# Four heads to a group in weighing the values, layer ends computed by channel, a two-pass gate product, and a new order of all engines

### What is the reference?

```python
# x: (16, 256, 128); every core computes 2 sequences of 256 tokens
x = L0_attn_y
xn = layernorm(x)
# layer 0: 16 heads of 64, all float32
q, k, v = (split_heads(xn @ W.T + b) for W, b in ((Wq, bq), (Wk, bk), (Wv, bv)))
s = softmax(q @ k.T / 8) @ v                        # per head, 256 x 256
s = merge_heads(s) @ Wo.T + bo                      # 1024 -> 128
g = silu(relu(xn @ w1 + b1) @ w2 + b2)              # 128 -> 512 -> 128
x = x + s * g
# layer 1: 16 heads of 8, weights binarized (alpha * sign(W))
xn = layernorm(x)
s = binlinear(attention(binlinear(xn, Wq, Wk, Wv)), Wp) + bp
h = layernorm(gelu(xn @ ternary(W_fc).T)) * ln_w + ln_b      # 512 wide
g = silu(h @ ternary(W_proj).T)                     # entries of W_proj: -1, 0, 1
x = x + s * g
```

### What was edited?

- The values of four heads are weighed in one bank, in two halves of 32 channels each ("pv" has 8 groups in place of 16); "wd", "r", "iv", "rc" and "ac" go by four heads too, and Wo is laid out for it.
- "o", "y" and "z" are computed by channel (weights stationary, tokens moving). The value bias stands in two extra columns of the attention output, ln_b in two extra columns of the normalized gate input, and biases are then per-partition scalars. "ob", "gb" and "pre" go away. The update is transposed back to tokens ("ut").
- The gate product of layer 1 is two fp32r passes (high and low part of the input); ln_w is multiplied into the input by GpSimd ("hw") in place of the weights.
- All orders are new, without the 23 filler products; 18 warm-up products stand ahead of the first transposition and 3 behind it, where 12 and 3 stood.

```diff
 TENSOR_ORDER = """
-warm0@ warm1@ warm2@ warm3@ warm4@ warm5@ warm6@ warm7@ warm8@ warm9@ warm10@ warm11@ x0@0 warm12@ warm13@ warm14@
-qk0_1@1 qk0_0@2 v0_0@3 qk0_2@4 qk0_3@5 sc0_0@67 sc0_1@01 v0_1@3 x1@2 ob0@4 qk0_4@6 qk0_5@1 sc0_2@30 pt1@5 r0_1@4 pt0@7
...
-x3@2*2 sx2_2@3640 pw2_0@5 h3_0@7 q3_0@1 k3_0@2 pw2_1@5 h3_1@0 q3_1@3 k3_1@6 sx2_3@1257 ab2_0@0 pw2_2@4*4 ss3_0@6102
-w3@7 pw2_3@4 ss3_1@3521 sh3_0@7*3 ht3_1@0 ht3_0@6 ab2_1@4 ss3_2@5103 z3@6 at2@2 sx3_0@4730 sh3_1@5 y2@2 sh3_2@6
-ss3_3@4135 sx3_1@2067*1 pw3_0@4*1 sx3_2@1605 sh3_3@2 pw3_1@3 sx3_3@7452 ab3_0@6*1 pw3_2@1 pw3_3@3*1 ab3_1@0*3 at3@7*4
-y3@4*3
+warm0@ warm1@ warm2@ warm3@ warm4@ warm5@ warm6@ warm7@ warm8@ warm9@ warm10@ warm11@ warm12@ warm13@ warm14@ warm15@
+warm16@ warm17@ x0@0 warm18@ warm19@ warm20@ qk0_1@1 qk0_0@2 qk0_3@3 v0_0@4 qk0_2@5 sc0_1@67 sc0_0@01 qk0_4@2 f0_1@4
...
+sx2_0@6507 sh2_3@4 pw2_1@1 ss2_2@3647 x3@2 pw2_0@0 sx2_3@1574 k3_0@2 ab2_0@0 q3_0@6 q3_1@4 w3@3 sh2_2@5 h3_1@1 h3_0@2
+k3_1@0 pw2_3@6 sx2_2@3475 ss3_1@2061 ss3_0@0724 pw2_2@5 sh3_1@1 ss3_3@3647 ab2_1@5 sx3_1@0137 sh3_0@6 at2@2 ss3_2@3574
+pw3_1@0 sx3_0@6127 sh3_3@3 y2@0 sx3_3@1473 sh3_2@2 pw3_0@5 sx3_2@6421 ut2@0 ht3_1@3 pw3_3@7 ht3_0@6 pw3_2@0 ab3_0@4
+ab3_1@2 z3@1 at3@5 y3@7 ut3@3
...
+        return f"{'pv' if h < FIRST1 else 'pw'}{item_of(h)}_{h % HEADS // GROUP}"
...
+                        pool.wait_ge(*made(f"r{(at - RW) // GROUPS}_{(at - RW) % GROUPS}"))
+                    pool.wait_ge(*done(f"iv{i}_{g}"))
+                    pool.tensor_tensor(inv_wide[:, at % RW],
+                                       row_inv[:, i * HEADS + GROUP * g:i * HEADS + GROUP * (g + 1), :]
+                                       .rearrange("p h (t a) -> p t h a", a=1).broadcast_to([P, TILES, GROUP, ROWS]),
+                                       ones[:, 0:ROWS].rearrange("p (t h d) -> p t h d", t=1, h=1)
+                                       .broadcast_to([P, TILES, GROUP, ROWS]), ALU.mult)\
...
-                elif kind == "pre":
-                    i = n[0]
...
-                    pool.tensor_tensor(x_rows[:, seq_of(i)], x_rows[:, seq_of(i)], bias_part[:, :, :], ALU.add)\
-                        .then_inc(step_sems["pre", "pool"], 1)
+                elif kind == "hw":
+                    i, t = n
+                    pool.wait_ge(loaded["lnw"], 16)
+                    pool.wait_ge(*done(f"hn{i}_{t}"))
+                    pool.tensor_tensor(gelu[seq_of(i)][:, t, :], gelu[seq_of(i)][:, t, :], lnw_rows[:, :], ALU.mult)\
...
+                elif kind == "bvc":
+                    pool.wait_ge(loaded["qkw0"], 16)
+                    pool.tensor_copy(attn_t[:, :, :, TOKENS:TOKENS + 2],
+                                     bv_e.rearrange("p (s e a) -> p s e a", s=1, a=1).broadcast_to([P, SEQS, ETILES, 2]))\
...
-            def transposed_inverses(name, i, p):
-                pe.wait_ge(*done(f"wd{i}_{p}"))
+            def transposed_inverses(name, i, g):
...
-                    last = pe.transpose(to[:, t * P:(t + 1) * P], inv_wide[:, (i * PAIRS + p) % RW, t, :], ident[:, :])
-                return last
...
+            def weighed_values0(name, i, g):
...
                     pe.wait_ge(*freed(f"v{i}_{part}"))
                 to, = room(name)
-                for kt in range(TILES):
-                    for k in range(2):
-                        h = 2 * p + k
-                        last = pe.matmul(to[k * DH0:(k + 1) * DH0, 0:TOKENS], v_rows[:, i, kt, h * DH0:(h + 1) * DH0],
-                                         probs_t[:, (i * HEADS + h) % RT, kt, :],
-                                         start=(kt == 0), stop=(kt == TILES - 1))
+                for a in range(DH0 // ROWS):
+                    for kt in range(TILES):
+                        for k, h in enumerate(heads):
+                            c = h * DH0 + a * ROWS
+                            last = pe.matmul(to[k * ROWS:(k + 1) * ROWS, a * TOKENS:(a + 1) * TOKENS],
+                                             v_rows[:, i, kt, c:c + ROWS], probs_t[:, (i * HEADS + h) % RT, kt, :],
+                                             start=(kt == 0), stop=(kt == TILES - 1))
                 return last
...
                         pe.wait_ge(*freed(f"f{i}_{n}"))
+                    to, = room(name)
+                    for c in range(CHUNKS):
+                        last = pe.matmul(to[:, 0:TOKENS], w2_sb[:, c, :], hid_t[:, c, :], start=(c == 0), stop=(c == CHUNKS - 1))
+                    return last
+                pe.wait_ge(*done("tern1"))
+                pe.wait_ge(step_sems["lnb", "pool"], 2)
+                for t in range(TILES):
+                    pe.wait_ge(*freed(f"ht{i}_{t}"))
+                to, = room(name)
+                for c in range(CHUNKS):
+                    pe.matmul(to[:, 0:TOKENS + 2], proj_t[:, c, :], hn_high[:, c, :], start=(c == 0), stop=False)
+                    last = pe.matmul(to[:, 0:TOKENS + 2], proj_t[:, c, :], hn_low[:, c, :], start=False, stop=(c == CHUNKS - 1))
+                return last
+            def attention_output0(name, i, half):
+                pe.wait_ge(loaded["wo"], 16)
+                pe.wait_ge(*done("bvc0"))
+                tiles = range(half * (ETILES // 2), (half + 1) * (ETILES // 2))
+                for g in range(tiles[0] // 2, tiles[-1] // 2 + 1):
+                    pe.wait_ge(*freed(f"pv{i}_{g}"))
+                if half == 0:
+                    to, = room(f"o{i}_1")
                 else:
-                    pe.wait_ge(*done("projw0"))
-                    for t in range(TILES):
-                        pe.wait_ge(*freed(f"ht{i}_{t}"))
+                    to = psum[:, banks_of[f"o{i}_1"][0]]
+                for e in tiles:
+                    last = pe.matmul(to[:, 0:TOKENS + 2], wo_t[:, e, :], attn_t[:, i, e, :], start=(e == 0), stop=(e == ETILES - 1))
+                return last
+            def update_by_token(name, i):
+                pe.wait_ge(*freed(f"o{i}_1" if i < SEQS else f"y{i}"))
                 to, = room(name)
                 for t in range(TILES):
-                    for c in range(CHUNKS):
-                        h = hid_t[:, c, t * P:(t + 1) * P] if i < SEQS else hn_t[:, t, c * P:(c + 1) * P]
-                        last = pe.matmul(to[:, t * D:(t + 1) * D], h, (w2_sb if i < SEQS else proj_tw)[:, c, :],
-                                         start=(c == 0), stop=(c == CHUNKS - 1))
-                return last
-            def attention_output0(name, i, t):
-                pe.wait_ge(loaded["wo"], 16)
-                for p in range(PAIRS):
-                    pe.wait_ge(*freed(f"pv{i}_{p}"))
-                to, = room(name)
-                for p in range(PAIRS):
-                    last = pe.matmul(to[:, 0:D], attn_t[:, i, p, t * P:(t + 1) * P], wo_t[:, p, :],
-                                     start=(p == 0), stop=(p == PAIRS - 1))
...
                 to, = room(name)
-                for t in range(TILES):
-                    last = pe.matmul(to[:, t * D:(t + 1) * D], attn1_t[:, t * P:(t + 1) * P], wp_t[:, :],
-                                     start=True, stop=True)
-                return last
+                return pe.matmul(to[:, 0:TOKENS], wp_t[:, :], attn1_t[:, :], start=True, stop=True)
...
-            def output_bias_product(name, _):
-                pe.wait_ge(loaded["wo"], 16)
-                pe.wait_ge(loaded["qkw0"], 16)
-                to, = room(name)
-                for p in range(PAIRS):
-                    last = pe.matmul(to[:, 0:D], bv_e[:, p:p + 1].broadcast_to([P, P]), wo_t[:, p, :],
-                                     start=(p == 0), stop=(p == PAIRS - 1))
-                return last
...
-            def gate_bias_product(name, _):
...
+                elif kind == "hh":
...
+                    src, _ = taken(act, f"ht{i}_{t}")
+                    act.activation(hn_high[:, :, t * P:(t + 1) * P], src.rearrange("p (c k) -> p c k", c=CHUNKS), ACT.Copy)\
+                        .then_inc(step_sems["hh", "act"], 1)
+                elif kind == "zr":
+                    i = n[0]
+                    room_for_gate(act, i)
+                    src, free = taken(act, f"z{i}")
+                    act.activation(z_half[:, :], src[:, 0:TOKENS], ACT.Identity, bias=(half_b2 if i < SEQS else half_b3)[:, 0:1],
...
                 elif kind == "ac":
...
+                    src, free = taken(dve, f"pv{i}_{g}")
+                    dve.tensor_tensor(attn_t[:, i, 2 * g:2 * g + 2, 0:TOKENS], src.rearrange("p (a q) -> p a q", a=2),
+                                      inv_cols[:, g % 2, :].rearrange("p (a q) -> p a q", a=1).broadcast_to([P, 2, TOKENS]),
+                                      ALU.mult).then_inc(free, 1)
...
+                elif kind == "hl":
...
+                        dve.wait_ge(*made(*(f"qk{k}_{p}" for k in ITEMS0 for p in range(PAIRS))))
+                    src, free = taken(dve, f"ht{i}_{t}")
+                    part = slice(t * P, (t + 1) * P)
```

(120 more changed lines are left out.)

215 lines of the change are left out of this document (97 added, 118 removed).

### What does the profiler show before the change?

One profiled execution on the slowest core, in us unless ns is written; L12 is line 12 of the kernel. 1 busy time (PEld: TensorE's weight loads), 2 busy tenths in 40 slices (PEclk: granted clock), 3 DMA queues, 4 the chain that ended last, 5 costly groups with the idle time before them and its releaser, 6 DMA issues.

```text
span 154.1 us, 4673 instructions; the slowest of 8 cores (150.4 to 154.1 us)
## 1 busy us (share of the span) xinstructions
PE 137.7 (89%) x1230; PEld 111.6 (72%) x1230; DVE 116.3 (75%) x285; ACT 101.3 (66%) x279; POOL 44.1 (29%) x59
## 2 busy tenths in 40 slices
PE   4736999999999999998999999999989788988981
PEld 4735989788778869997978885668966656754571
DVE  1245787999979576599999979988886979986312
ACT  3253669998959674196989999521486955369520
POOL 6255103010131420013098606200033994003000
PEclk9965599999999999999999999999999999999997
DMA  3999930000000000000000000000000000010000
GB/s 51 217 334 290 270 109 2 0 0 4 0 4 4 0 4 0 0 6 4 0 4 0 0 0 9 0 4 0 0 6 0 0 4 0 0 38 4 4 0 34
DMA packets 2904, 5.43 MB, mean 35 GB/s; under 512 B 320, under 2 KB 1344, under 8 KB 2880
## 3 DMA queue, kind: packets, MB, share of 16 engines
q1 hardware_dynamic: 2448, 4.06, 9.2%
q10 hardware_dynamic: 432, 1.07, 2.5%
HBM read 4.87 MB, written 0.26 MB: 33 GB/s over the span
## 4 chain that ended last, share of the span: by engine, by line
PE 77%; DMA 7%; issue 6%; DVE 5%; ACT 3%; SPq 1%; POOL 0%; DVEq 0%; ACTq 0%; POOLq 0%
PE psum L480 10%; PE psum L461 10%; PE psum L450 8%; DMA x_rows<-y 7%; PE psum L416 5%; PE psum L526 5%; PE psum L516 5%; PE psum L417 4%; PE psum L418 4%; PE psum L610 4%; PE psum L676 3%; PE psum L468 3%; PE psum L597 2%; PE psum L577 2%; PE psum L587 2%
## 5 line engine op out<-in xcount | busy, mean ns | idle before, releaser
L781 ACT ACTIVATE probs<-psum,neg_max 128x256 f32<-128x256 f32 x64 | 30.0, 495 | 7.5 <-DVE neg_max L1008 5.4
L1008 DVE TENSOR_REDUCE neg_max<-psum 128x2 f32<-128x512 f32 x32 | 20.8, 682 | 2.1 <-PE psum L450 1.9
L787 ACT ACTIVATE probs_t<-psum 128x512 f32<-128x512 f32 x32 | 16.6, 604 | 8.0 <-PE psum L597 6.4
L1020 DVE TENSOR_REDUCE max_wide<-psum 128x2 f32<-128x512 f32 x32 | 19.9, 682 | 1.2 <-PE psum L577 1.2
L369 POOL TENSOR_TENSOR inv_wide<-row_inv,ones 128x256 f32<-128x256 f32 x16 | 9.7, 615 | 37.6 <-DVE row_inv L1027 37.6
L461 PE MATMUL psum<-ident,probs 128*128 128x128 f32 x128 | 18.6, 277 | 0.7 <-ACT probs L781 0.3
L461 PEld LDWEIGHTS psum<-ident,probs 128*128 128x128 f32 x128 | 14.2, 140 | 4.0 <-issue 3.0
L480 PE MATMUL psum<-probs_t,v_rows 128*64 128x256 f32 x128 | 15.8, 386 | 0.0
L781 ACT ACTIVATION_READ_ACCUMULATOR probs<-psum,neg_max 128x1 f32 x64 | 14.5, 227 | 0.0
L770 ACT ACTIVATE qk_high<-psum,qk_first_sb 128x256 fp32r<-128x256 f32 x16 | 7.8, 490 | 6.5 <-PE psum L450 3.9
L416 PE MATMUL psum<-xt_high,qk_high_w 128*128 128x256 f32 x32 | 10.7, 334 | 1.5 <-DVE xt_low L991 1.5
(11 more groups left out here) (191 smaller groups left out, 347.7 us busy)
## 6 DMA issues: line engine op xcount, KB each, us to landing
qk_rest_sb<-qk_rest SPq DMA_DIRECT2D x2, 256.0 KB, 9.2
wv_raw<-wv ACTq DMA_DIRECT2D x1, 512.0 KB, 8.1
wo_t<-wo SPq DMA_DIRECT2D x1, 512.0 KB, 11.4
wqk_xt<-wqk_t SPq DMA_DIRECT2D x1, 512.0 KB, 14.3
wqk_x<-wqk_rows SPq DMA_DIRECT2D x1, 512.0 KB, 14.1
qk_first_sb<-qk_first ACTq DMA_DIRECT2D x1, 274.5 KB, 5.4
x_rows<-y SPq DMA_DIRECT2D x2, 128.0 KB, 7.5
qk_rest_sb<-qk_rest ACTq DMA_DIRECT2D x1, 256.0 KB, 10.6
```

The source lines that it names most:

```text
L781: last = act.activation(probs[:, h % RP, t, :], src[:, t * TOKENS:(t + 1) * TOKENS], ACT.Exp, bias=neg_max[:, h % RM, t:t + 1], accum_out= ...
L787: act.activation(to, src, ACT.Exp).then_inc(free, 1)
L1008: dve.tensor_reduce(neg_max[:, h % RM, :], src.rearrange("p (t k) -> p t k", t=TILES), AX.X, ALU.max, negate=True).then_inc(own, 1)
L1020: dve.tensor_reduce(max_wide[:, unit1(i, u) % 2, :, at], src.rearrange("p (t k) -> p t k", t=TILES), AX.X, ALU.max, negate=True).then_inc( ...
```

### What were the times without the change?

| quantity | value |
|---|---|
| time, median of 3 runs | 155.07 us (154.27 to 164.38) |
| span of the profiled execution, slowest core | 154.1 us (cores: 150.4 to 154.1) |
| TensorE (PE) busy | 137.7 us, 89% |
| VectorE (DVE) busy | 116.3 us, 75% |
| ScalarE (ACT) busy | 101.3 us, 66% |
| GpSimd (POOL) busy | 44.1 us, 29% |
| chain that ended last, share of TensorE | 77% |
| the same chain: DMA, "issue", DVE, ACT | 7%, 6%, 5%, 3% |

### What was expected?

TensorE, busy for 137.7 of 154.1 us, was taken to bound the kernel. 155.1 - 4.8 (net TensorE work) - 1.5 (fillers) - 1.2 (start) = 147.6 us; predicted 147.5 us, range 142.5 to 152 us.

### Faster or slower?

The edit saved 4.0% of the run time.

| quantity | before | after |
|---|---|---|
| time, median | 154.67 us (154.08 to 164.38, 4 runs) | 148.39 us (148.05 to 148.82, 4 runs) |
| ratio after / before, 95% interval | | 0.9602 (0.9562 to 0.9642) |
| span, slowest core of the profiled execution | 154.1 us | 146.8 us |
| median span of a core | 151.6 us (152 cores, executions beside the experiments) | 144.65 us (32 cores) |
| TensorE busy | 137.7 us (89%) | 128.6 us (88%) |

The change makes the kernel 6.3 us (4.0%) faster. In some later executions (16 of 21 of the new kernel and its variants, 3 of 48 of the old kernel and its variants) pairs of cores were granted a clock of only 0.81 from about 15 us on, and the kernel then took 158 us or more; these cores are left out, and kernels are compared by the median span of the cores whose mean clock was above 0.9.

What follows compares the result with a forecast made beforehand.

Steps and rivals of the forecast that it cites:

- Weighing four heads at once would cost 1.3 us more: Weighed values on TensorE: sixteen instruction groups at 1.07 us, 17.1 us in all against 15.8 us, so 1.3 us more.
- Eight transpositions of inverses fewer, 1.8 us: TensorE's transpositions of inverses: eight of the sixteen go, at 0.23 us each, so 1.8 us less.
- Two bias products fewer, 3.0 us: Bias products on TensorE: both go; at sixteen instructions in 1.98 us they cost 3.0 us.
- The two-pass gate, 2.2 us over both items: Gate product on TensorE: eight fp32r passes take 0.85 us against 1.98 us in float32, 2.2 us less over both.
- Four update transpositions, 0.9 us more: Transposing the update back on TensorE: four added transpositions cost 0.9 us more.
- The fillers cost 1.5 us: Filler products held 7.5 us of TensorE, mostly in waits; 1.5 us comes back for those that delayed real work.
- The start is worth 1.2 us: Kernel start: six more warm-ups close most of TensorE's idle gap between 7 and 10 us; 1.2 us less counted.
- No gain or loss from the new order: New order, and GpSimd multiplying ln_w ahead of the gate's transpositions: neither gain nor loss counted.
- The way to the other side that the prediction named: Last 40 us: without fillers, half clock for a third costs about 13 us, ending near 160; over 2% slower: chance 0.05.

### Why was the prediction right, and where its steps were not?

The prediction was 147.5 us, in a range of 142.5 to 152; the kernel took 148.39 us. The main cause of the 6.3 us is less work on TensorE, which was busy for 89% of the span before and held 77% of the chain. Its busy time fell from 137.7 to 128.6 us. The median core went from 151.75 to 144.95 us, measured side by side: 6.8 us. Work put back into the new kernel shows the greater part of that. With 4.8 us of dummy products (the inverses transposed twice, twelve identity products in place of the two bias products) the median core took 148.15 us, 3.2 us more; that was another session, whose old kernel had a median core of 151.6 us. With the gate product of layer 1 in float32 again it took 146.0 us, 1.05 to 1.35 us more. Together that is 4.3 to 4.6 of the 6.8 us.

The rest is not shown piece by piece. In the old kernel, taking out the 23 fillers saves 1.45 us on the median core, and 21 warm-ups save 0.85 us, and with these the pieces do add up to 6.55 to 6.85 us. But that agreement hides two opposite amounts, which show when the time is split at the last transposition of normalized inputs, with which the last item starts (medians of the eight cores of the profiled executions). Behind it, the old kernel took 39.7 us and without fillers 38.25; the new kernel has no fillers either and takes 40.1 us, and 41.15 with the float32 gate. So there, as an estimate from these rows, 2.5 to 3 us were lost. Ahead of it the time fell by 7.5 us, from 103.15 to 95.6. The dummies put 3.1 us of that back and the float32 gate 0.55; in the old kernel, 21 warm-ups take 1.5 us from this stretch and leaving out the fillers 0.9. That leaves 1.5 us, or 2.4 without the fillers, for what no run changes alone: the four-head values and the new order.

- **Weighing four heads at once would cost 1.3 us more: wrong in sign, as far as the rows show.** The prediction took two of layer 1's groups of sixteen products at 1.07 us for one new group of 32. The new group held the chain for 1.93 us, and all eight were busy for 14.8 us where the old sixteen took 15.8; on the chain the old ones held 15.2 us (all 128 products) and the new ones 12.7 us (224 of 256), which is 14.5 us for all. The step that failed is the doubling: a group has a price of its own beside its products, in the old kernel too, where 8 products of the old form held the chain for 1.01 us and 16 for 1.88. The four-head form was not put back by itself. The Trainium skill, "TensorEngine Tiling (Array Packing)", section When to Use Tiling, gives 2x column tiling for a stationary side 64 wide and 4x for one 32 wide. By that the two forms take equal array time, and the trace agrees to within that 1 us.

```profile
33.84 1.01 PE psum L480 x8
...
38.43 1.88 PE psum L480 x16
```

- **Eight transpositions of inverses fewer, 1.8 us: right.** Made twice in the new kernel, they kept TensorE busy for 5.0 us in place of 3.2.
- **Two bias products fewer, 3.0 us: right as TensorE time** (the twelve dummies took 3.0 us), but with the 1.8 us above it came to 3.2 us of time and not 4.8. About a third of this TensorE time did not show. Between the first and the last transposition of inputs on one core, the dummies raised TensorE's busy time by 3.9 us, as part of them overlaps other products, and cut its idle time from 4.3 to 3.5 us.
- **The two-pass gate, 2.2 us over both items: about twice what it gave.** The product itself was priced a little low: eight fp32r passes run in 1.1 us (the first starts at 138.85 us, what follows the last at 139.94), where 0.85 was counted, against 1.98 us for the float32 product, so 0.9 us an item and not 1.1. The Trainium skill, "FP8 and Floating Point Precision", section TensorE Precision Notes, says that true float32 takes four passes through the array; two passes in place of four is close to the factor seen here. But with the float32 product back, and VectorE freed of the low parts, the median core took only 1.05 to 1.35 us more. That the rest was lost because VectorE is waited for there is likely, but it was not tried by itself.
- **Four update transpositions, 0.9 us more: too small.** On the slowest core they held the chain for 0.22, 0.28, 0.37 and 0.42 us, 1.3 us in all, the later ones in the part of the kernel where the clock is lower.
- **The fillers cost 1.5 us: right for the old kernel.** Without them it took 153.74 us against 154.66, and its median core 1.45 us less; its clock stayed at 1.00 from 110 to 145 us.
- **The start is worth 1.2 us: about right, for a reason told only in part.** The warm-ups alone made the old kernel 0.9 us faster, and left half of its cores at half clock for a while: on three of these four cores a second gap of 1.9 to 2.5 us stood behind the first transposition. In the new order that gap is 0.66 us, and in its first profiled execution the clock is 1.00 from 0 to 20 us on all eight cores. In a later one, two cores whose first input came late had 0.83 between 10 and 20 us with the same 21 warm-ups. With 15 in the new kernel, a core whose first products ran at half clock took 96.4 us from the first to the last transposition of inputs where one at full clock took 95.6: 0.8 us. The Trainium skill, "TensorE: Matmul & The Clock Gate", section "What's actually happening", puts it as "the default state is throttled, and activity releases the throttle"; the first products ran at 0.50 behind a gap and at 1.00 without one.
- **No gain or loss from the new order: wrong.** From the last transposition of inputs to the end the middle core took 40.1 us where it had taken 39.7, and the slowest core 42.4 where it had taken 39.8, with less to do. TensorE waits there for GpSimd's stacked scores (1.60 us) and VectorE's maxima (1.66 us), and then the clock falls to half. How much of this is the order and how much the clock or GpSimd's new product with ln_w was not separated.
- **The way to the other side that the prediction named did happen, at a fifth of its size on the slowest core.** It said that without fillers the clock would fall in layer 1 and cost 13 us. In the new kernel it fell on every core of the profiled execution. Two cores that reached the last item at 104.2 and 104.4 us ended at 144.1 and 146.8 us; their mean clock between 110 and 140 us was 0.89 and 0.72, which is 6.6 and 16.8 us at half clock (30 us x 2 x 0.11 and 0.28). So ten more microseconds at half clock went with 2.5 us more time. Two further cores, at 0.77 and so with 7 us more at half clock than the first, took 0.7 and 1.2 us more. On the first two cores TensorE is busy for 73% and 82% of that stretch, so part of its work there has time to spare. This is a comparison of cores, and no run holds the clock up there; fillers at the new order's own waits were not tried, so whether they would win this back is open.

Windows of these two cores of the kernel after, core 2 and then core 3:

```profile
110.00:140.00 30.00, 21.92 (x220) 12.27 (x218) 21.84 (x46) 18.26 (x35) 9.46 (x8) 0.89 0.02 6
```

```profile
110.00:140.00 30.00, 24.48 (x218) 13.82 (x217) 21.59 (x45) 17.27 (x32) 9.46 (x9) 0.72 0.02 6
```

That TensorE's work sets the time was right and is shown. That the end came out within 1 us of the sum is in part luck, because the misses had opposite signs: the values gained 0.7 to 1 us where 1.3 us of loss were counted, while the gate, the bias products, the update transpositions and the new order's last stretch gave less.

### What carries over to other kernels?

Price TensorE work from rows of the same form and of the same number of products in a group, and do not expect all of it in the time: here, with VectorE and ScalarE busy for 78% and 68%, 4.8 us of it made 3.2 us, and about 1.8 us of it in the gate made 1.05 to 1.35. Look at every gap ahead of the first real product, not only at the one that warm-ups fill: here three of the four cores that lost the clock with as many warm-ups as the new kernel has had a wait of 1.9 to 2.5 us behind the first transposition. Fillers belong to one order of the work: the old order lost 0.9 to 1.45 us by them and kept its clock from 110 to 145 us without them, and the new order has none and loses its clock behind 115 us. And pieces measured one at a time can add up to the whole by accident; a milestone in the middle of both kernels shows whether each gained where the whole did.

### What did the runs show of the hardware that was not expected?

- Small groups of column-tiled products have a price per group: 16 instructions of the form 128x32 by 256 columns took 1.07 us, 32 took 1.93 us, and 64 in a row took 3.59 us; of the form 128x64, 8 took 1.01 us and 16 took 1.88:

```profile
74.74 3.59 PE psum L491 x64
```

- Half clock late in the kernel was cheap: between two cores, 10 us more of it went with 2.5 us more time, where TensorE was busy for 22 to 24 of 30 us.
- Whether TensorE keeps its clock at the start differs from core to core of one execution by when the core's input lands: with 15 warm-ups the same program ran its first products at 1.00 on core 6 and at 0.50 on core 7. They ended 3.4 us apart, 2.6 us of which is core 7's later first transposition and 0.8 us the stretch from there to the last one.
